# Rescheduling the side work of a two-half attention and recurrent-gate kernel, with LN's inverse root moved to GpSimd

**Profiler page.** How to read it: one execution, slowest core, us unless ns; L and a number is a source line. 1 busy time by engine, 2 the same in 40 slices (tenths; PEclk the granted TensorE clock), 3 DMA queues, 4 the chain that set the end, 5 groups by cost and what they waited for, 6 DMA issues and landing times.

```text
span 2517.2 us, 58448 instructions
## 1 busy us (share of the span) xinstructions
PE 2119.3 (84%) x24737; PEld 1214.4 (48%) x24838; DVE 1696.5 (67%) x3770; ACT 1264.0 (50%) x2040; POOL 773.3 (31%) x654
## 2 busy tenths in 40 slices
PE   4678888979798885669789999999999999998953
PEld 2556555656556553334345455444544545444432
DVE  7666565665646454447878888787887887777337
ACT  3323434242434221215666676766677666766723
POOL 1234141423332011162425254243452432412110
PEclk9879999999999997878999999999999999999987
DMA  4001010101101011143323134141331412213063
GB/s 148 18 18 58 29 51 18 52 25 45 43 10 52 2 52 55 47 136 108 93 75 114 51 79 135 42 123 58 85 119 44 120 50 77 77 36 106 31 234 134
DMA packets 131540, 179.28 MB, mean 71 GB/s; under 512 B 9120, under 2 KB 95136, under 8 KB 131280
## 3 DMA queue, kind: packets, MB, share of 16 engines
q1 hardware_dynamic: 129104, 175.02, 22.6%
q10 hardware_dynamic: 2176, 0.52, 0.1%
HBM read 97.40 MB, written 77.59 MB: 70 GB/s over the span
## 4 chain that ended last, share of the span: by engine, by line
PE 64%; DVE 23%; ACT 7%; issue 4%; POOL 2%; DMA 0%; SPq 0%; DVEq 0%; POOLq 0%; ACTq 0%
PE general L897 11%; PE general L583 10%; PE out_of_heads L771 9%; DVE maxima L1462 8%; PE scores L726 6%; PE general L569 4%; PE general L908 4%; PE general L549 3%; PE turned_scores L740 3%; PE out_of_heads L657 3%; PE out_of_heads L667 2%; PE scores L615 2%; PE general L557 2%; PE out_of_heads L791 1%; PE scores L675 1%
## 5 line engine op out<-in xcount | busy, mean ns | idle before, releaser
L1462 DVE TENSOR_REDUCE maxima<-scores 128x1 f32<-128x512 f32 (+3 forms) x1536 | 796.1, 552 | 228.5 <-PE scores L702 117.2
L1095 ACT ACTIVATE probs_turned<-turned_scores 128x512 f32<-128x512 f32 x1152 | 680.0, 601 | 353.5 <-PE turned_scores L702 180.0
L726 PE MATMUL scores<-k_stacks,q_stacks 59*128 59x512 bf16 (+3 forms) x1536 | 444.7, 335 | 59.8 <-DVE maxima L1462 54.0
L740 PE MATMUL turned_scores<-q_stacks,k_stacks 61*128 61x512 bf16 (+3 forms) x1536 | 436.5, 329 | 9.4 <-ACT probs_turned L1095 9.4
L726 PEld LDWEIGHTS scores<-k_stacks,q_stacks 59*128 59x128 bf16 x1536 | 124.0, 94 | 286.8 <-DVE maxima L1462 220.0
L1792 POOL TENSOR_TENSOR ln_low<-ln 128x512 bf16<-128x512 f32 x128 | 140.8, 1107 | 278.5 <-DVE ln L1444 278.5
L1771 POOL TENSOR_SCALAR ln<-x_for_attention,ln_mean_var,ln_rstd 128x256 f32<-128x256 f32 x104 | 129.0, 1251 | 184.7 <-DVEq L1551 96.8
L1023 ACT ACTIVATE gate_tanhs<-general,feature_vectors 128x512 f32<-128x512 f32 x96 | 66.0, 687 | 204.6 <-PE general L583 200.3
L1707 POOL TENSOR_TENSOR state_low<-state_doubled,state_high 128x2048 bf16<-128x2048 f32 x14 | 57.0, 4069 | 363.0 <-ACT state_high L1029 363.0
L1063 ACT COPY values_odd_and_heads_out<-out_of_heads 128x512 f32<-128x512 f32 x64 | 37.4, 585 | 240.2 <-PE out_of_heads L667 238.5
L771 PE MATMUL out_of_heads<-probs_turned,values 128*17 128x512 f32 (+3 forms) x1536 | 154.5, 498 | 0.0
(11 more groups left out here) (262 smaller groups left out, 5322.4 us busy)
## 6 DMA issues: line engine op xcount, KB each, us to landing
x_after_attention<-x_residual SPq DMA_DIRECT2D x16, 1024.0 KB, 5.2
x_times_wo<-x_wo_out SPq DMA_DIRECT2D x64, 256.0 KB, 2.2
q_stacks<-q_stack SPq DMA_DIRECT2D x64, 256.0 KB, 4.6
k_stacks<-k_stack SPq DMA_DIRECT2D x64, 256.0 KB, 4.8
x_for_attention<-in_x SPq DMA_DIRECT2D x8, 1024.0 KB, 5.4
x_residual<-in_x SPq DMA_DIRECT2D x8, 1024.0 KB, 5.4
x_for_attention<-x_after_attention SPq DMA_DIRECT2D x8, 1024.0 KB, 5.4
ffn_h<-x_times_wo SPq DMA_DIRECT2D x32, 256.0 KB, 5.9
```

Of the source, the lines that this page charges most:

```text
L726: mx = pe.matmul(bank_s[:, first * P:(first + tiles) * P], QS[at_s:at_s + QROWS, r, i * P:(i + 1) * P], KS[at_s:at_s + QROWS, r, k0 * P:(k ...
L740: ex = pe.matmul(bank_t[:, first * P:(first + tiles) * P], KS[at_t:at_t + KROWS, r, j * P:(j + 1) * P], QS[at_t:at_t + KROWS, r, i0 * P:(i ...
L1095: nc.scalar.activation(PR[:, s % SLOTS, :], TB[s % 2][:, :], ACT.Exp).then_inc(sem["ex_taken"], 1)
L1462: r = dve.tensor_reduce(MP[:, gg % 2, g, at:at + 1], max_bank[m][:, first * P:(first + tiles) * P], AX.X, ALU.max)
```

**Old kernel.**

- time, median of 3 runs: 2518.53 us (2517.84 to 2527.41)
- the profiled execution, its own time: 2519.05 us
- span of its profile: 2517.2 us, mean granted TensorE clock 0.938
- busy over the span: TensorE 2119.3 us (84%), VectorE 1696.5 (67%), ScalarE 1264.0 (50%), GpSimd 773.3 (31%)
- stretch 250 to 1000 us (linear half): TensorE 622.8 of 750 us, VectorE 425.1, clock 0.90 to 0.96
- stretch 1300 to 2250 us (softmax half): TensorE 913.2 of 950 us, VectorE 762.5, ScalarE 658.2, clock 0.99 to 1.00

**Reference program.**

```
x = in_x                                        # (8, 1024, 256), 16 heads of 16
x = x + linear_attention(layernorm(x)) @ Wo     # softplus features, causal running sums
x = x + ffn(layernorm(x))
x = x + softmax_attention(layernorm(x)) @ Wo2   # causal, ALiBi slopes
x = x + ffn(layernorm(x))

layernorm(x) = (x - mean) / sqrt(var + 1e-5)
ffn(x): c = in_c;  for t: f, i = sigmoid(x_t @ wf.T + c @ uf.T + bf), sigmoid(x_t @ wi.T + c @ ui.T + bi)
                          c = f * c + i * tanh(x_t @ wc.T + c @ uc.T + bc)
        h = tanh(x @ wo.T + c_final @ uo.T + bo)        # the recurrence runs over the 8 batches
```

**Modification.** The integer guess and the Newton rounds are removed from VectorE. VectorE now only aggregates the statistics, and GpSimd computes `(var + eps) ** -0.5` with two operations, for both LNs and both halves, and signals `rstd`. In the softmax half, LN2's statistics stand at steps 25, 28-30 and 33-36 instead of 26-33. The three operations of each gate group are several steps apart instead of on three consecutive steps, and the second no longer waits for itself; the last operation of the last group stands at step 5 of the next stage. The bf16 copy of the state on ScalarE (128x2048 at step 143) becomes two halves at steps 19 and 23 of the next stage, and GpSimd's low part of the state moves behind two sums. The high part of LN1's result is turned at step 140 of the stage before, the low part at step 0, and the first query unit's matmuls stand at steps 2, 4, 5, 6 with three pairs each, instead of 4, 5, 6 with four. In the linear half, the second batch's LN1 is normalised at four steps instead of one, and three of the six weight splits and a set of constants stand at other steps of the start.

```diff
+LN2_AT = (25, 28, 29, 30, 33, 34, 35, 36)
+LN1_AT = (62, 63, 64, 65, 66, 67, 68, 69)
+GATE_AT = (((91, 94, 95), (103, 107, 111), (127, 131, 135), (139, 143)),
+           ((91, 92, 93), (104, 105, 106), (127, 128, 129), (140, 141, 142)))
+GATE_REST = 5
+HIGH_AT = (19, 23)
+TURN_AT = (140, 0)
...
             def fill_kind(b, k):
+                if batch_in(b + 1) and k in (2, 4, 5, 6):
+                    return "qk", (0, 0), 3 * (2, 4, 5, 6).index(k), 3, 0
...
-                        if u in (1, 2):
-                            return "qk", (0, u - 1), 4 * j, 4, 2 if j == 1 else 0
+                        if u == 2:
+                            return "qk", (0, 1), 4 * j, 4, 2 if j == 1 else 0
...
             def turns(b, k):
-                if batch_in(b + 1) and k in (0, 2):
-                    if k == 0:
-                        pe.wait_ge(sem["ln_low2"], 4 * norms_to(2, "ln1", b + 1))
-                    turn_both(XN, XL, k // 2)
+                if batch_in(b + 2) and k == TURN_AT[0]:
+                    pe.wait_ge(sem["ln_norm2"], 4 * norms_to(2, "ln1", b + 2))
+                    turn_both(XN, XL, 0)
+                if batch_in(b + 1) and k == TURN_AT[1]:
+                    pe.wait_ge(sem["ln_low2"], 4 * norms_to(2, "ln1", b + 1))
+                    turn_both(XN, XL, 1)
...
-                    if k == BATCH - 1 and b < B:
-                        state_high()
+                if batch_in(pb - 1) and k in HIGH_AT:
+                    half = HIGH_AT.index(k)
+                    if half == 0:
+                        act.wait_ge(sem["gate_used"], w.next("gate_used"))
+                    i = nc.scalar.copy(CP[0][:, half, :], CS[:, half, :])
...
                 elif n == 1:
-                    step(dve.scalar_tensor_tensor(out=TG[:, 1, :], in0=TG[:, 1, :], scalar=1.0, in1=TG[:, 2, :],
-                                                  op0=ALU.add, op1=ALU.mult))
+                    dve.scalar_tensor_tensor(out=TG[:, 1, :], in0=TG[:, 1, :], scalar=1.0, in1=TG[:, 2, :],
+                                             op0=ALU.add, op1=ALU.mult).then_inc(sem["dve_step"], 1)
...
-            def newton(which, n):
...
-                    step(dve.tensor_tensor(NY[:, :], rs, rs, ALU.mult))
...
+            def aggregate(phase, which, taken):
+
+                dve.wait_ge(sem["dve_step"], w.at(taken))
+                for t in range(NT):
+                    i = dve.bn_aggr(MV[:, which, t, :], ST[:, t, :])
+                i.then_inc(sem[f"stat{which + 1}_{phase}"], 1)
...
+                    places = (77, 77, 77, 77) if fb == 0 else (78, 86, 105, 106)
...
                 if b == -2 and k == 80:
-                    split_weights(0, 0, [QK[:, r, :] for r in range(2)], 0)
-                if b == -2 and k == 81:
+                    split_weights(0, 0, [QK[:, r, :] for r in range(2)], 0, (0,))
+                if b == -1 and k == 4:
+                    split_weights(0, 0, [QK[:, r, :] for r in range(2)], 0, (1,))
+                if b == -1 and k == 6:
                     set_rows()
+                if b == -1 and k in (7, 8):
+                    split_weights(8, 4, WS, 2, (k - 7,))
...
             def layer_norm(phase, which, src, b):
+                pool.wait_ge(sem[f"stat{which}_{phase}"], b + 1)
+                pool.tensor_scalar(VE[:, :], MV[:, which - 1, :, 1], LN_EPS, None, ALU.add
+                                   ).then_inc(sem["pool_step"], 1)
+                pool.wait_ge(sem["pool_step"], w.next("pool_step"))
+                pool.tensor_tensor(RS[:, which - 1, :], VE[:, :], minus_half[:, :], ALU.pow
+                                   ).then_inc(sem[f"rstd{which}_{phase}"], 1)
...
-                if batch_in(pb - 1):
-                    state_low(2, pb - 1)
...
+                if batch_in(pb - 1):
+                    state_low(2, pb - 1)
+                if batch_in(fb):
                     for c in (2, 3):
                         add_h(fb, c)
```

More of the change, by code:

```diff
@@ L157, in mixer_kernel @@
         for phase in (1, 2):
-            for name in ("xa_full", "stat1_", "stat2_", "ln_norm", "ln_low", "pk_raw", "v_ready", "o_taken", "o_low",
+            for name in ("xa_full", "stat1_", "stat2_", "rstd1_", "rstd2_", "ln_norm", "ln_low", "pk_raw", "v_ready", "o_taken", "o_low",
                          "x2_in", "x3_done", "x3_out"):
@@ L197, in mixer_kernel @@
         VE = sb("ln_var_eps", [P, NT], F32)
-        NY = sb("ln_newton", [P, NT], F32)
+        minus_half = sb("minus_half", [P, NT], F32)
         RS = sb("ln_rstd", [P, 2, NT], F32)
@@ L1130, in fill_softmax @@
                 if batch_in(nb):
-                    if k in (1, 3):
-                        turned_in(XT1, k // 2)
+                    if k == TURN_AT[1] + 1:
+                        turned_in(XT1, 1)
                     if k in (7, 11, 47, 55):
@@ L1137, in fill_softmax @@
                     values_in(nb, 2 * (31, 39).index(k))
+                if batch_in(fb) and k == TURN_AT[0] + 1:
+                    turned_in(XT1, 0)
                 if batch_in(fb) and k in (5, 9, 33, 37) and (fb or k > 9):
@@ L1150, in fill_softmax @@
                         gate_in(2 * ((k - 68) // 12) + (k - 68) % 12 - 10)
-                    if k == BATCH - 1 and b < B:
-                        state_high()
+                if batch_in(pb - 1) and k in HIGH_AT:
[3 more added lines that the diff above has]
+                    i = nc.scalar.copy(CP[0][:, half, :], CS[:, half, :])
+                    if half:
+                        i.then_inc(sem["state_high"], 1)
             def values_in(nb, c):
@@ L1250, in step @@
                 dve.wait_ge(sem["dve_step"], w.next("dve_step"))
+            taken = {}
             def gates(phase, group):
@@ L1274, in gate_op @@
                 elif n == 1:
-                    step(dve.scalar_tensor_tensor(out=TG[:, 1, :], in0=TG[:, 1, :], scalar=1.0, in1=TG[:, 2, :],
-                                                  op0=ALU.add, op1=ALU.mult))
+                    dve.scalar_tensor_tensor(out=TG[:, 1, :], in0=TG[:, 1, :], scalar=1.0, in1=TG[:, 2, :],
+                                             op0=ALU.add, op1=ALU.mult).then_inc(sem["dve_step"], 1)
+                    taken["gate"] = w.later("dve_step")
                 else:
+                    dve.wait_ge(sem["dve_step"], w.at(taken["gate"]))
                     dve.scalar_tensor_tensor(out=cs, in0=first, scalar=0.5, in1=TG[:, 1, :],
                                              op0=ALU.mult, op1=ALU.add).then_inc(sem["gate_used"], 1)
-            def newton(which, n):
[L1283 to L1295, removed]
-                    step(dve.tensor_tensor(NY[:, :], rs, rs, ALU.mult))
[L1297 to L1304, removed]
+            def aggregate(phase, which, taken):
[3 more added lines that the diff above has]
+                i.then_inc(sem[f"stat{which + 1}_{phase}"], 1)
             def last_state_low(phase, half):
@@ L1324, in _ @@
                 dve.memset(OB[n][:, :], 0.0)
+            dve.memset(minus_half[:, :], -0.5)
             dve.memset(QKP[1][0:3 * H, 0, :], 1.0)
@@ L1504, in take_banks @@
                 nb, pb = b + 1, b - 1
+                if batch_in(b + 2) and k == TURN_AT[0] + 1:
+                    turned_in(XT1, 0)
                 if batch_in(nb):
-                    if k in (1, 3):
-                        turned_in(XT1, k // 2)
+                    if k == TURN_AT[1] + 1:
+                        turned_in(XT1, 1)
                     if k in (31, 39):
@@ L1525, in fill_softmax @@
                 if batch_in(pb):
[L1526 to L1536, removed]
@@ L1537, in fill_softmax @@
-                    for group, first in enumerate((91, 104, 127, 140)):
-                        if first <= k < first + 3:
-                            gate_op(group, k - first)
-                if batch_in(fb):
[L1541 to L1552, removed]
+                    for t, at in enumerate(LN2_AT):
+                        if k == at:
+                            if t == 0:
+                                dve.wait_ge(sem["x3_done2"], 4 * (pb + 1))
+                            i = dve.bn_stats(ST[:, t, :], XR[:, t, :])
+                            if t == NT - 1:
+                                i.then_inc(sem["dve_step"], 1)
+                                taken[1] = w.later("dve_step")
@@ new lines, in fill_softmax @@
+                    if k == LN2_AT[-1] + 1:
+                        aggregate(2, 1, taken[1])
+                    for group, places in enumerate(GATE_AT[b == B]):
+                        if k in places:
+                            gate_op(group, places.index(k))
+                if batch_in(pb - 1) and k == GATE_REST:
+                    gate_op(3, 2)
+                if batch_in(fb):
+                    for t, at in enumerate(LN1_AT):
+                        if k == at:
+                            if t % 2 == 0:
+                                dve.wait_ge(sem["h_added"], 4 * fb + t // 2 + 1)
```

(47 more changed lines are left out.)

**Forecast.** The prediction took TensorE to set the softmax half's pace. Softmax waits (20 + 5 us), the linear half (11 us) and the start (2 us and about as much) gave about 40 us, discounted to 36: 2,482 us, between 2,460 and 2,508.

**Outcome.** Change in run time: -2.9%.

With the change the kernel takes 2447.95 us (median of 4 runs, 2447.7 to 2451.72), against 2522.69 us of the kernel before on the same chip (4 runs, 2517.84 to 2527.41): a ratio of 0.9707, 95% interval 0.9681 to 0.9733.

What follows compares the result with a forecast made beforehand.

Steps and rivals of the forecast that it cites:

- Softmax half, waits for VectorE: Softmax half: two fifths of TensorE's 49.6 us of waits for VectorE, in 109 short waits, come back, 20 us.
- The prediction's first sentence: Softmax half: TensorE sets the pace, being busy 913 of 950 us there.
- ScalarE's state copy: Softmax half: copying in two parts shortens ScalarE's longest stop; half of TensorE's 9.4 us wait for exponentials returns, 5 us.
- The start: Start of the kernel: 2 us gained from the first LN and about as much from the moved weight splits.
- The linear half: Linear half: a third of the 34 us of VectorE time removed returns, 11 us, since only some steps wait for VectorE.
- GpSimd's power as the way to a loss: Step 56, eight stages: at 5 us, LN2's low part turns about 4 us late; near 2,535 us; slower had 0.06.

**Why the prediction was wrong.**

The direction was right, and the largest of the forecast terms, the Newton rounds' time on VectorE in the softmax half, was right in kind and nearly in size. The time came out at 2448 us instead of 2,482, below the range of 2,460 to 2,508, because two terms of the sum, the state copy and the start, were far too small; a third, the linear half, was too large. In what follows a chunk is 128 rows of a batch in the linear half (64 in all), marked by ScalarE's copy of its result.

The main cause of the measured gain is that side work was taken out of places where an engine's queue held up the softmax steps: the Newton rounds on VectorE in steps where VectorE is full, and the state copy on ScalarE at the end of each stage. The time from the first to the last exponential, that is the softmax stages, fell from 1243.7 to 1192.4 us, 51.3 of the 71.4 us by which the profiled execution got shorter. With the Newton rounds (and LN2's statistics) put back alone it grew by 22.8 us and the kernel took 2481.8 us, 33.8 more; with the copy and the gate operations ahead of it put back alone it grew by 17.0 us and the kernel took 2468.2 us, 20.3 more. The other large part of the gain is the start, 18.7 us, only partly explained.

- *Softmax half, waits for VectorE: 20 us, as two fifths of the 49.6 us that TensorE waited.* With the Newton rounds put back, the stretch from the first to the last exponential takes 22.8 us more, so the size is near. The way to it was not sound, and the near size is luck. TensorE's recorded waits fell only to 35.4 us and rose only to 47.6 with the rounds put back, 12.2 us for 22.8 of time; the rest had stood in its busy time: the same 156 matmuls of ten steps at LN2 counted as busy for 10.52 us before and 9.28 us after. The gain is no share of a wait. Where VectorE was the pace (11.74 of 12.33 us busy in these ten steps before), its whole removed time came back and more: 2.9 us a stage with LN2's rounds put back. Where TensorE was the pace (11.26 of 11.52 us in the ten steps of LN1's rounds), the same rounds were worth 0.3 us. The prediction's first sentence, that TensorE sets the pace of the softmax half, holds for most steps and not for these. LN2's statistics at the old steps with the power kept took 2449.0 us, so the operations count, not their places.
- *ScalarE's state copy: 5 us, as half of a 9.4 us wait.* This step failed most in its mechanism. The forecast priced the length of a stop ("in two parts shortens the longest stop") by a wait that TensorE showed. The copy stood at step 143 behind a wait of up to 2.0 us for VectorE's last gate operation and then took 1.9 us, and all that time no exponential was made. The trace of before had the bound (1150 to 2400 us: busy, mean ns, idle before it):

```profile
L1029 ACT CAST state_high<-state_doubled 128x2048 bf16<-128x2048 f32 x7 | 13.3, 1899 | 12.1 <-DVE state_doubled L1278 12.1
```

That is 25 us of stopped queue for seven copies. Put back with the last gate group and GpSimd's low part of the state, it costs 17.0 us between the first and the last exponential, though TensorE's wait for exponentials rises only from 1.1 to 7.7 us; the tail, at a mean clock of 0.76 and not 0.81, took 6.8 us more. With the copy in one piece at step 19 the kernel took 2446.1 us: halving the copy was worth nothing, and moving it out from behind the wait was what gained.
- *The start: 4 us.* The traces show 18.7 us up to the ninth chunk. With two of the moved weight splits put back the kernel took 2455.7 us, 7.8 more, and 7.7 us of delay arose between the fifth and the ninth chunk; the forecast gave all of the moved splits 2. They hold VectorE for 5.5 us; TensorE's two stops behind the splits took 3.44 and 4.31 us and not 1.06, and it was at the lower clock for longer (0.78 of full speed over 55 us with the splits put back, 0.91 with the change). The Newton rounds put back cost 6.7 us up to the ninth chunk. Most of what is left shows ahead of the first chunk already (75.4 us before, 68.2 after, 70.0 with the Newton rounds put back), and its cause stays open: the first weight split and the constants were not put back alone. The profiled execution with the change was itself about 2 us later at its first chunk than those of three of four kernels with the same start.
- *The linear half: 11 us, as a third of the VectorE time removed.* It gave nothing: the 9th to the 64th chunk takes 775.7 us before and 778.1 after, and 0.7 us more with the Newton rounds put back, at the same mean clock. TensorE's wait for the masked scores, 38.3 us, was for the most part no wait for the Newton rounds: it fell to 34.0 us, rose to 38.3 again with the rounds put back, and the stretch took 0.7 us more for these 4.3.
- *GpSimd's power as the way to a loss.* It costs 1.67 us for 128x8 values and 0.26 us for the addition ahead of it, far above the 0.22 us of the row used for it, but below the 5 us feared. GpSimd's 2 us per LN found room, and no new wait of TensorE at LN2's turning appeared in the inner stages.
- *Not in the sum.* In stages where the clock did not fall the change gained 6.9 us; Newton rounds, copy and LN1's turning put back one at a time return 3.8, 2.1 and 0.3 of them, and 0.4 of the rest stand where gate operations were pulled apart, which was not put back alone. The clock fell less often, too: from the first to the last exponential TensorE spent 23.6 us at the lower clock before and 8.1 us after.

**What to carry to other kernels.**

Bound side work on an in-order queue by its own stop, the idle time ahead of it plus its length, and read both from the row of the engine that stops (25 us here, of which 17.0 came back); the wait that TensorE shows, 9.4 us, was only a part, as its busy time hides slow feeding. It is a bound and no price: the same copy with no wait ahead of it stopped ScalarE for 1.9 us and cost nothing. Ask step by step which engine is the pace: removed time came back whole where that engine was full and hardly or not at all elsewhere (2.9 us, 0.3 us and nothing for the same rounds in two places of the softmax half and in the linear half). Move an operation away from the wait ahead of it before cutting it in pieces, and lay two traces side by side by marks that both have before arguing from totals.

**What the runs showed of the hardware.**

A VectorE operation with two inputs in SBUF stood still while GpSimd worked. In the kernel before, the first squaring of LN2's rounds takes 0.93 to 0.94 us in five stages, where the same operation takes 0.17 us later in the stretch. VectorE's timeline of the fourth stage:

```profile
1651.01 0.76 DVE L1462 TENSOR_REDUCE maxima<-scores 128x1 f32<-128x256 f32 x2
1651.68 0.94 DVE L1296 TENSOR_TENSOR ln_newton<-ln_rstd 128x8 f32<-128x8 f32 x1
...
1653.72 0.17 DVE L1296 TENSOR_TENSOR ln_newton<-ln_rstd 128x8 f32<-128x8 f32 x1
```

And GpSimd's there:

```profile
1651.33 1.26 POOL L1720 TENSOR_TENSOR x_for_attention<-x_for_attention,ffn_h 128x512 f32<-128x512 f32 x1 [3.22 <-ACT ffn_h L1042]
```

GpSimd's addition ends at 1652.59 and the squaring at 1652.62 us; all five agree so. The 91 other squarings overlap no GpSimd instruction, and none of them takes over 0.25 us. The reduce that overlaps the same addition is not longer than others (0.76 us for two pieces). With this stop of 0.77 us the twelve operations took 2.75 us there and not the 2.1 of the mean LN, which is most of why taking them out shortened those steps by 3 us. The Trainium skill says on its page "SBUF — State Buffer", under "Who interferes with whom", that a VectorE instruction with two SBUF inputs contends with a GpSimd instruction that reads SBUF, and that the order of issue decides which of two contending instructions blocks the other. The trace agrees, with 0.94 us against 0.17.

TensorE's granted clock fell behind some of the copy's stops. With the copy put back at the end of the stage, a stage with a 3.4 us dip to the lower clock (1.2 GHz) behind the stop took 156.0 or 156.3 us, one without 153.8 to 154.6. In the kernel before, three such dips and one of 6.8 us stood at the edges of the inner stages; with the change none falls in them, and one after them, at 2209 us.
